# A gapped number row, a convolution bias added once, and message products in the two row halves of the array

### What is the reference?

```python
def _ggnn_forward(h, edge_matrix, w_ih, w_hh, b_ih, b_hh, edge_src, edge_dst, edge_type):
    A = edge_matrix.reshape(T, M, H)             # T = 8 types, M = H = 64
    Ht = jnp.einsum('tmh,nh->tnm', A, h)         # the message products
    msg = Ht[edge_type, edge_src]
    m_agg = jax.ops.segment_sum(msg, edge_dst, num_segments=N)
    ...
def _sage_conv(x, edge_index, W_l, b, W_r):
    msgs = x[src]
    agg = jax.ops.segment_sum(msgs, dst, num_segments=x.shape[0])
    ...
    return mean @ W_l + b + x @ W_r

h = jnp.maximum(_layernorm(x, axis=-1), 0.0)
h1 = jax.nn.relu(_sage_conv(h, edge_index, W1_l, b1, W1_r))
x = x + _sage_conv(h1, edge_index, W2_l, b2, W2_r)
```

### What does the change do?

Three parts. The number row for the comparison L1663 is stored as 7 rows of 56 with two unused elements behind each, and read so; the result is written as before. The bias of the second convolution is no longer added by a product with a row of ones behind each block's product, but once to all node rows `x`, on VectorE. For the message products the rows of two blocks lie in partitions 0 to 63 and 64 to 127, with the weights in both halves, so a product uses 64 rows of the array; the odd blocks are turned by a plain product with the identity in place of the transpose.

```diff
+        rows_T = ring_mem[:, 11 * CE:12 * CE].rearrange("p (s c) -> p s c", s=2)
...
-        iota_h = spare[:, 0:IW // 2].bitcast(FP16)
-        S0 = IW // 2
+        ROWS = 7
+        WIDE = CW // ROWS
+        iota_h = spare[:, 0:P128 // 2].bitcast(FP16)
+        iota_rows = spare[:, P128 // 2:P128 // 2 + ROWS * (WIDE + 2) // 2].bitcast(FP16).rearrange("p (r c) -> p r c", r=ROWS)
...
+            (w_typ[D:P128, :], t["A_T"])
...
-                            nc.vector.tensor_scalar(hot_hi[w % HOTS][:, 0:CW], iota_h[:, 0:CW], codes[:, GW + w:GW + w + 1], None, ALU.is_equal) \
+                            nc.vector.tensor_scalar(hot_hi[w % HOTS][:, 0:CW], iota_rows[:, :, 0:WIDE], codes[:, GW + w:GW + w + 1], None, ALU.is_equal) \
...
             rest_of_sums(0, RC)
+            dve.wait_ge(x_ahead, 32)
+            order(nc.vector.tensor_tensor(x[:, 0:NBS, :], x[:, 0:NBS, :], b_out.unsqueeze(1).to_broadcast([P128, NBS, D]), ALU.add))
             mask_far()
...
-                nc.scalar.activation(hT[0:D, j % 2, :], bank(2 + j % 2)[0:D, :], ACT.Copy).then_inc(rows_lifted, 1)
+                nc.scalar.activation(rows_T[:, j % 2, :], bank(2 + j % 2)[:, 0:2 * P128], ACT.Copy).then_inc(rows_lifted, 1)
...
+            act.dma_start(b_out, t["c2_b"].to_broadcast([P128, D])).then_inc(x_ahead, 16)
...
                 for k in range(GB):
-                    last = nc.tensor.transpose(bank(2 + j % 2)[0:D, k * P128:(k + 1) * P128], h[:, j * GB + k, :],
-                                               ident[:, :])
+                    to = bank(2 + j % 2)[half(k), k // 2 * P128:(k // 2 + 1) * P128]
+                    if k % 2 == 0:
+                        last = nc.tensor.transpose(to, h[:, j * GB + k, :], ident[:, :])
+                    else:
+                        last = mm(to, h[:, j * GB + k, :], ident[:, :], start=True, stop=True)
...
                 for k in range(GB):
-                    if j >= 1:
-                        pe.wait_ge(msg_settled, (j - 1) * GB + k + 1)
-                    mm(bank(4 + k), hT[:, j % 2, k * P128:(k + 1) * P128], w_typ[:, :], start=True, stop=True) \
-                        .then_inc(msg_formed, 1)
+                    if j >= 1 and k % 2 == 0:
+                        pe.wait_ge(msg_settled, (j - 1) * GB + k + 2)
+                    mm(bank(4 + k), rows_T[half(k), j % 2, k // 2 * P128:(k // 2 + 1) * P128], w_typ[half(k), :],
+                       start=True, stop=True).then_inc(msg_formed, 1)
...
-                    mm(bank(1)[:, cols], tT[:, 0, cols], w_c2[:, :], start=True, stop=False)
-                    last = mm(bank(1)[:, cols], ones[0:1, :], b_c2[:, :], start=False, stop=True)
+                    last = mm(bank(1)[:, cols], tT[:, 0, cols], w_c2[:, :], start=True, stop=True)
```

More of the change, by code:

```diff
@@ L224, in build_gnn @@
         w_c2 = sb("w_c2", [H, 2 * D])
-        b_c2 = sb("b_c2", [1, 2 * D])
         bpart = sb("bpart", [3, H], BF16)
@@ L269, in build_gnn @@
         spare = tT[:, 1, :]
-        iota_h = spare[:, 0:IW // 2].bitcast(FP16)
-        S0 = IW // 2
+        ROWS = 7
+        WIDE = CW // ROWS
+        assert CW % ROWS == 0 and WIDE % 2 == 0 and IW == CW
+        iota_h = spare[:, 0:P128 // 2].bitcast(FP16)
+        iota_rows = spare[:, P128 // 2:P128 // 2 + ROWS * (WIDE + 2) // 2].bitcast(FP16).rearrange("p (r c) -> p r c", r=ROWS)
+        S0 = P128 // 2 + ROWS * (WIDE + 2) // 2
+        SPARE_2 = tT[:, 0, SN:GN]
         slot_f = spare[0:GW, S0:S0 + P128]
@@ L277, in build_gnn @@
         e0_list = spare[0:1, S0 + P128 + 32:S0 + P128 + 32 + GW].bitcast(I32)
-        most_rows = spare[:, S0 + P128 + 96:S0 + P128 + 96 + SUB]
-        assert S0 + P128 + 96 + SUB <= GN
+        most_rows = SPARE_2[:, 0:SUB]
+        assert S0 + P128 + 96 <= GN
         lo_f, code_f = (hT[0:GW, 0, SN + n * P128:SN + (n + 1) * P128] for n in range(2))
@@ L309, in build_gnn @@
         assert free_at[0] + AHEAD * TL * W <= at_zone and 1728 + SB * D <= 1920
+        bias_at = NB * D - D
+        assert rel_at + NGC * TL // 2 <= bias_at
+        b_out = zone[:, bias_at:bias_at + D]
         def xp(b, first, last):
@@ L665, in build_gnn @@
             (w_l0o[:, 0:D], t["L0_W3"]), (b_l0o[:, 0:D], t["L0_b3"].to_broadcast([P128, D])),
-            (w_typ[0:D, :], t["A_T"]), *((tab[SG * SN:NP, :], t["x"][SG * SN:NP, :]) for tab in (tab_u, tab_v, tab_h, tab_q)),
+            (w_typ[0:D, :], t["A_T"]), (w_typ[D:P128, :], t["A_T"]), *((tab[SG * SN:NP, :], t["x"][SG * SN:NP, :]) for tab in (tab_u, tab_v, tab_h, tab_q)),
             (w_hh[0:D, 0:2 * D], t["w_hh_T"][:, 0:2 * D]), (w_hh[0:D, 3 * D:4 * D], t["w_hh_T"][:, 2 * D:3 * D]),
@@ L672, in build_gnn @@
             (w_c1r[D:D + 1, :], t["c1_b"]),
-            (b_c2[:, D:2 * D], t["c2_b"]),
             (r_pp2T, t["pp_W2_T"]), (r_w1aT, t["pi_W1_T"][:, 0:D]), (r_w1bT, t["pi_W1_T"][:, D:2 * D]),
@@ L682, in build_gnn @@
         ALL_LOADED = 16 * (len(LOADS) + 1)
-        N_CONSTS = 27
+        N_CONSTS = 25
         N_LATE = 3
@@ L942, in _ @@
             for tile_, value in ((ones[:, :], 1.0), (ones_b[:, :], 1.0), (eps_c[:, :], EPS),
-                                 (hT[D:P128, :, :], 0.0), (w_typ[D:P128, :], 0.0), (w_l0n[D:P128, :], 0.0), (hT[D:D + 1, :, :], 1.0),
+                                 (hT[D:P128, :, :], 0.0), (w_l0n[D:P128, :], 0.0), (hT[D:D + 1, :, :], 1.0),
                                  (tT[D:D + 1, :, :], 1.0), (w_l0o[:, D:D + 1], 0.0), (b_l0o[:, D:D + 1], 1.0),
                                  (w_ih[:, 3 * D:4 * D], 0.0), (w_hh[0:D, 2 * D:3 * D], 0.0),
-                                 (w_uv[D:D + 1, 0:D], 0.0), (b_c2[:, 0:D], 0.0)):
+                                 (w_uv[D:D + 1, 0:D], 0.0)):
                 const(nc.gpsimd.memset(tile_, value))
@@ L1460, in _ @@
             dve.wait_ge(consts, N_CONSTS + N_LATE)
-            nc.vector.tensor_copy(iota_h, wide_f)
+            nc.vector.tensor_copy(iota_h, wide_f[:, 0:P128])
+            nc.vector.tensor_copy(iota_rows[:, :, 0:WIDE], wide_f.rearrange("p (r c) -> p r c", r=ROWS))
             nc.vector.tensor_copy(slot_f, wide_f[0:GW, 0:P128])
```

### What did one profiled run look like?

How to read it: one execution, slowest core, us unless ns; L and a number is a source line. 1 busy time by engine, 2 the same in 40 slices (tenths; PEclk the granted TensorE clock), 3 DMA queues, 4 the chain that set the end, 5 groups by cost and what they waited for, 6 DMA issues and landing times.

```text
span 7638.6 us, 166704 instructions
## 1 busy us (share of the span) xinstructions
PE 6650.0 (87%) x35133; PEld 3361.7 (44%) x35133; DVE 4913.9 (64%) x16097; ACT 3097.5 (41%) x5005; POOL 5038.0 (66%) x6109
## 2 busy tenths in 40 slices
PE   6999999956777777777769999999999899998998
PEld 4666666533333333333323444444444344443443
DVE  7777777646777777777746777777777733332332
ACT  4777777634445555455523333333333201110000
POOL 4544545257777777777747777777777376654776
PEclk9999999975665655665679999999999999998999
DMA  4333333332222222222222222222222266665765
GB/s 125 107 106 107 106 106 107 114 108 85 83 83 84 86 82 87 83 82 85 85 48 59 62 61 61 62 60 61 60 60 62 69 177 172 167 168 157 200 195 156
DMA packets 773997, 769.60 MB, mean 101 GB/s; under 512 B 242490, under 2 KB 585591, under 8 KB 773815
## 3 DMA queue, kind: packets, MB, share of 16 engines
q1 hardware_dynamic: 575703, 589.32, 24.8%
q0 software_dynamic: 147776, 160.99, 10.6%
q10 hardware_dynamic: 50400, 17.87, 1.0%
HBM read 581.15 MB, written 187.29 MB: 101 GB/s over the span
## 4 chain that ended last, share of the span: by engine, by line
PE 58%; POOL 12%; issue 12%; DVE 9%; DMA 4%; DVEq 2%; ACT 2%; ACTq 0%; POOLq 0%; SPq 0%
POOL zone L1045 9%; PE ps L2394 7%; PE ps L2555 7%; PE ps L2184 7%; PE ps L2202 6%; PE ps L2209 5%; PE ps L2386 4%; PE ps L2560 4%; DMA zone<-tab_msg,idx 3%; POOL zone L1085 3%; PE ps L2358 2%; DVE zone L1378 2%; PE ps L2200 2%; PE ps L2413 2%; PE ps L2404 1%
## 5 line engine op out<-in xcount | busy, mean ns | idle before, releaser
L1045 POOL DMA_INDIRECT zone<-tab_msg,idx x1664 | 1721.4, 1034 | 526.9 <-issue 462.3
L1045 POOL DMA_INDIRECT zone<-tab_u,idx x1664 | 1580.7, 950 | 600.1 <-issue 479.9
L2024 ACT ACTIVATE zone<-ps 128x792 fp8e4<-128x792 f32 x1200 | 963.3, 829 | 981.6 <-PE ps L2358 967.8
L1378 DVE TENSOR_TENSOR zone<-ps,zone 128x512 f32<-128x512 f32 x1664 | 1064.0, 686 | 367.0 <-PE ps L2386 335.6
L2184 PE MATMUL ps<-zone 128*128 128x64 f32 (+1 forms) x6656 | 839.2, 284 | 330.1 <-DMA zone<-tab_msg,idx 325.6
L2358 PE MATMUL ps<-zone 128*128 128x396 bf16 x2400 | 905.5, 488 | 234.2 <-ACT zone L2024 146.1
L2184 PEld LDWEIGHTS ps<-zone 128*128 128x128 f32 (+1 forms) x6656 | 758.2, 198 | 490.4 <-issue 438.2
L2394 PE MATMUL ps<-zone,w_bas 128*64 128x512 f32 x3328 | 899.1, 619 | 0.0
L2555 PE MATMUL ps<-zone 128*128 128x512 fp8e4 x3332 | 844.3, 383 | 24.4 <-DMA zone<-adj 14.0
L1663 DVE TENSOR_SCALAR zone<-tT,zone 128x392 bf16<-128x392 f16 x2400 | 779.3, 325 | 0.0
L1337 DVE SCALAR_TENSOR_TENSOR zone<-zone,ps 128x512 f32<-128x512 f32 x832 | 567.0, 687 | 269.8 <-ACT zone L1925 166.9
(11 more groups left out here) (323 smaller groups left out, 8824.5 us busy)
## 6 DMA issues: line engine op xcount, KB each, us to landing
zone<-adj SPq DMA_DIRECT2D x238, 768.0 KB
adj<-zone SPq DMA_DIRECT2D x150, 784.0 KB
zone<-in_dst_row SPq DMA_DIRECT2D x832, 128.0 KB, 2.7
zone<-in_ea_T SPq DMA_DIRECT2D x416, 128.0 KB, 2.6
zone<-src_lin SPq DMA_DIRECT2D x2448, 0.5 KB
zone<-adj SPq DMA_DIRECT2D x34, 896.0 KB
tab_msg<-zone SPq DMA_DIRECT2D x104, 256.0 KB, 2.1
zone<-tab_msg,idx POOLq DMA_INDIRECT x1664
```

The costliest lines, as they stand in the source:

```text
L1045: nc.gpsimd.indirect_dma_start(out=gat(e, u)[:, k, :], out_offset=None, in_=table, in_offset=bass.IndirectOffsetOnAxis(ap=idx[:, u, k:k + ...
L1378: nc.vector.tensor_tensor(zed[:, b % SL, :], bank(2 + b % 2), inter[:, u % 2, b % 2, :], ALU.mult) \
L2024: nc.scalar.activation(staging[m][:, :, at_ * 2 * WN:(at_ + 1) * 2 * WN].rearrange("p b (w d) -> p w b d", w=2), pair_[:, :, 0:CX].rearran ...
```

### How fast was the old version?

| what | value |
|---|---|
| time, median of 3 (lowest, highest) | 7642.43 us (7638.81, 7652.46) |
| the profiled execution: its time, its span | 7640.1 us, 7638.6 us |
| TensorE busy (matmuls) | 6650.0 us, 87% |
| VectorE busy | 4913.9 us, 64% |
| ScalarE busy | 3097.5 us, 41% |
| GpSimd busy | 5038.0 us, 66% |
| granted TensorE clock, mean | 0.868 of full speed |

### Did it help?

Change in run time: -1.6%.

The changed kernel takes 7521.82 us (median of 4 runs, 7517.14 to 7528.07) beside 7643.43 us of the kernel before in the same runs. The ratio is 0.984 with a 95% interval of 0.9823 to 0.9857: 121.6 us, 1.6%, faster. The profiled execution has a span of 7519.5 us, 119.1 us less than before.

What follows compares the result with a forecast made beforehand. TensorE was taken to bound the message stage and first convolution, GpSimd's gathers the adjacency stage. Savings of 38 (convolution), 30 (messages) and 25 us (gapped row) sum to 93 us, so 7550 us, range 7465 to 7625.

Steps and rivals of the forecast that it cites:

- Where each part acts: Whole kernel: TensorE sets the pace in message stage and first convolution, GpSimd's message gathers in the stage building the adjacency.
- perhaps 70 us of the 140 come back: Adjacency stage: the gapped row frees GpSimd from VectorE's port hold, recovering perhaps 70 of 140 us excess gather time.
- the 0.1 us forecast: Adjacency stage: 392 elements at half speed cost VectorE about 0.1 us more each, 240 us over 2400.
- I charge 45 us for busy chunks: Adjacency stage: slower comparisons on VectorE, which already holds gathers up for 56.6 us, cost 45 us; net gain 25 us.
- Messages, 30 us: Message stage: overlapping row halves save 37 us, turning odd blocks costs some 7 us back; 30 us taken.
- the turning of the odd blocks by plain products: Message stage: odd blocks turn by a plain matmul, giving some 7 us back.
- Convolution, 38 us: First convolution: 196 bias passes, 49.9 us busy and partly overlapped, go; 38 us comes off the path.
- while TensorE already streams adjacency: Convolution: the one addition replacing the bias matmuls runs on VectorE while TensorE already streams adjacency.
- The strongest way to the other side: Adjacency stage: one element per cycle, 0.3 us more per comparison, VectorE becomes limit, kernel near 7800 us; chance of slower 0.08.

### Why was the prediction right in sum and off in its terms?

The main cause of the outcome is GpSimd's message gathers in the recurrent stage. They took 1034 ns each while VectorE's comparison of 392 numbers could use its fastest mode, and 981 ns once the numbers were read as seven rows. Those are means: the median gather stayed (947 and 944 ns), and the long ones shrank (the longest from 2882 to 1741 ns). Over 1664 gathers that is 88.8 us, and the stage, which the gathers pace, fell by 91.0 of the 119.1 us that the span lost. With the seven rows alone the gathers took 983 ns and the stage fell by 86.9 us. With fourteen rows, gapped alike, the gathers kept 1037 ns, and the comparison stayed at 322 ns. With the numbers stored flat in 32 bits the comparison was as slow as with seven rows (420 against 405 ns), but the gathers rose to 1171 ns and the kernel took 7887.25 us. So neither gaps nor pace explain it; what is left is the mode in which VectorE runs the comparison. The longest fast comparison took 547 ns against a median of 310, the longest of the seven-row ones 417 against 404: VectorE had been held up too, and at this comparison no longer is. By the Trainium skill, page "SBUF — State Buffer", section "Who interferes with whom", a VectorE instruction in a two-port mode that comes first keeps GpSimd off the shared port pair for its whole length, and the other way round. By its page "VectorE: DVE Perf Modes", section "What auto-detection actually checks", such a mode needs outer dimensions that are both even or equal. The traces agree with both: 7 rows against one flat row of 392 leave the mode, 14 rows do not. The port itself is not seen in a trace; that it is the thing held is inferred from these three kernels and the pages.

Point by point:

- **Where each part acts** was right: TensorE in the message stage and the first convolution, GpSimd's gathers in the recurrent stage.
- **The gathers, "perhaps 70 us of the 140 come back"** (140 us is what they took beyond the gathers of the interaction stage). The mechanism was right, 88.8 us came back. The comparison grew by 80 ns, near the 0.1 us forecast.
- **"I charge 45 us for busy chunks"**, VectorE making the gathers wait. This step failed. VectorE's busy share of the recurrent stage rose from 73% to 85% (1462.81 and 1700.67 of 2000 us), but the gathers' waits for its indices went from 56.6 to 58.2 us. VectorE had been spending its slack waiting for sums of gathered rows: within those 2000 us it waited 276.1 us for them before and 43.8 us after. It would have been due for more slowing: with the row of 128 numbers gapped as well, the waits for indices did rise, to 109.1 us, and the stage gained only another 7.8 us.
- **Messages, 30 us.** 16.7 came. The row halves do overlap: the products fell by 40.6 us, where I had 37. The term that was mis-sized is the turning of the odd blocks by plain products, put at 7 us: in the timeline the turning of four blocks went from 0.44 to 1.16 us, 19 us over the 26 groups of four. TensorE's busy time in the stage fell by 19.4 us, and its idle time grew by 2.7 us. The Trainium skill, page "TensorEngine Tiling (Array Packing)", section "When to Use Tiling", has two row tiles for 64 rows; the trace agrees, 0.25 us a pass (52.9 over 208) after 0.45 us.
- **Convolution, 38 us.** 18.2 came. The term itself was too small: with the bias part alone the stage fell by 51.7 us, and TensorE's busy time in it by 59.0 us, since the products beside the bias passes took less as well (47.3 to 33.9 us). The step that I left out is that VectorE's program moves. In the changed kernel VectorE pauses for about 3 us, twice in each of five trips of a loop, before and within its sums of blocks, and TensorE idles behind it; the stage is 33.5 us longer for it than with the bias part alone. The same pauses come with the seven rows alone, where the untouched stage grew by 24.8 us, and they go when two VectorE clears elsewhere are made into one instruction: 859.7 to 826.3 us. The queue of VectorE's instructions moves 38 packets in the stage with pauses and 14 without, and both pauses that were looked at hold packets. So the loop's code is brought in again on each trip, by the packets; which of its instructions lie where was not looked at. The Trainium skill, page "Runtime: NRT & Kernel Launch", section "Instruction fetch mechanics", says that a taken branch to code outside the loaded window stalls for its fetch, and the trace agrees in that the first pause of each pair lies where a new trip of the loop begins.
- **The bias sum on VectorE "while TensorE already streams adjacency"**, so off the path. This step failed too, by about 7 us. The addition holds VectorE for 6.7 us, TensorE runs out of adjacency products behind it, and waits 7.4 us for what VectorE makes next, where it waited 0.7 us before.
- **The strongest way to the other side**, one element per cycle and 0.3 us more for each comparison, did not happen: 80 ns more.

The forecast of 7550 us was 28 us too high. The charge of 45 us that was not due and 21 us more in the recurrent stage (91 where I had 70) outweighed what the messages and the first convolution fell short by (13 and 20 us), so errors of opposite sign hid each other in the sum, and how near it came is in part luck. The interaction stage, which nothing in the change touches, took another 9.0 us (2185.8 and 2194.8 us); across the experiments it took 2187.2 to 2192.7 us, and this was not explained.

### What carries over to other kernels?

Where GpSimd issues gathers while VectorE runs fast 16-bit operations, compare a gather's mean and longest time with a stage in which VectorE doesn't: an excess can be bought back by making VectorE slower in a mode that leaves GpSimd alone, as long as VectorE has slack to pay for it (80 ns for each of 2400 comparisons here). A stage that no edit touched can still move, by 25 us here, when a loop's code shifts; so judge each part of a change in its own stage, and look at the instruction queue's packets when an engine idles on "issue". Work moved off TensorE in one long piece can still stop it once, 7.4 us here, if VectorE has something else to make for it right behind. When a product is split into row halves, price the step that brings its rows into the other half.

### What did the runs show of the hardware beyond that?

A single long VectorE addition holds up a gather as well. In the changed kernel the bias sum, with both inputs in SBUF, ran from 6019.00 us for 6.69 us, and the gather that started inside it took 6.92 us:

```profile
6019.00 6.69 DVE L1864 TENSOR_TENSOR x_nodes<-x_nodes,zone 128x6272 f32<-128x6272 f32 x1
6019.58 6.92 POOL L1094 DMA_INDIRECT zone<-tab_h,src_i  x1 [0.30 <-issue]
...
6026.81 0.96 POOL L1094 DMA_INDIRECT zone<-tab_h,src_i  x1 [0.31 <-issue]
...
6028.30 0.69 PE L2518 MATMUL ps<-zone 128*64 128x64 f32 x8 [7.39 <-DVE zone L1790]
```

The longest gather of that table took 1321 ns before and 1314 ns with the seven rows alone, without this addition; with the bias part alone it was 7225 ns. TensorE's wait of 7.39 us in the last line is for VectorE, not for this gather. Shorter operations with two SBUF inputs may be a source of what is left above 950 ns in the recurrent stage, but VectorE runs the same one of 128x256 for each chunk in the interaction stage (416 of them, 422 ns), where the gathers take 950 to 953 ns; that was not tried.

A comparison 1.3 times as long did far more than 1.3 times the harm: it went from 325 ns with the flat 16-bit row to 420 ns with the 32-bit row, and the gathers' excess over those of the interaction stage from 84 to 218 ns (1171 against 953), with a longest gather of 4038 ns after 2882.
